# One kernel, four edits: a fourth staging place for expert weights, a scalar-column multiply, row sums moved to ScalarE, and fewer tiles turned by TensorE

## Chip, cores and metric

One core of a Trainium2 chip. The metric is the device time of one execution, in microseconds; lower is better. Three runs of the kernel before took 351.7, 349.71 and 351.37 us, median 351.37.

## What is computed

The reference, cut to what matters (x is 32 x 64 x 512, so 2048 rows of 512; 8 experts, 2 per row):

```python
w = weights[conditions]
c = jnp.einsum('bct,bcd->bdt', x, w)
h = c * lax.rsqrt(mean(c * c, -1) + 1e-6) * rms_weight      # 2048 rows
probs = softmax(h @ router_w);  topv, topi = top_k(probs, 2);  topv /= sum(topv)
moe = sum over the two chosen experts e of topv_e * ((silu(h @ w_gate[e]) * (h @ w_up[e])) @ w_down[e])
sh  = (silu(h @ sw_gate) * (h @ sw_up)) @ sw_down
out = x + moe + sh
```

## The kernel before, in words

Every matrix product of the expert part is made of three fp16 products (high x high, high x low, low x high), so weights, h and the gated activation a are each split into a high fp16 half and a low one, after scaling by a power of two taken from a maximum or a sum of magnitudes.

There are NT = 16 tiles of 128 rows. First the 16 condition products are made and normalised to h (high and low, one `h` place per tile; tiles 0 to 9 lie in the room of later weights, 10 to 15 in the tensor `h`), stored to HBM as `h_rows`, and turned by DMA into `hT`. Then one loop of N = 55 steps runs on all engines, each with its own instruction queue in order:

- steps 0 to 7: the shared expert on tiles 0 to 7 of h. Beside them the rows are routed: choice of two experts (`choose`, step 1), order of the experts (step 2), one-hot marks (steps 3, 4), the inversion by TensorE (`invert`, step 5), from which VectorE makes the slot tables (`slot_tables`, L861, step 5) that the gathers need, and the step tables (L831);
- steps 8 to 46 (R0 = 8, NR = 39, R1 = 47): routed tiles. GpSimd gathers 128 rows of `h_rows` into one of four ring places (L583) at its step t-4, the tile is turned, the step's expert is applied, and the result is scattered to `y_rows` (L590);
- steps 47 to 54: the shared expert on the other 8 tiles, while the routed results come back (L451) and are combined (L604 on GpSimd, L917 and L919 on VectorE).

What each engine does in step t: TensorE `gate_up(t)` (L1160, 12 matmuls), `fold`/`spread` of an expert's maxima where due (L1247, L1252), `down(t-2)` (L1203, 6 matmuls), `transpose_a(t-1)` (L1185), and `turn_rows(t+2)` (L1175, eight 128x128) if that tile is TensorE's. ScalarE: `silu_gate(t)` (L1016), weight sums (L994) and high halves (L1000, L1006) where due, `take_y(t-2)` (L1047), `scale_rows(t)` (L1023), `a_high(t-1)` (L1030), and `lift_rows(t+2)` (L1036), the copy of a tile that TensorE turned. VectorE: `gated(t)`, which is the gate product (L879), the row maximum of |a| (L882), q (L884), r (L886) and the y scale (L888 or L891), then the expert scales (L699 to L732) where due, `a_low(t-1)` (L896), the low halves of weights (L741, L750). SyncE issues the DMA transposes (`turn_rows(t+3)`, L427, one queue with everything else that it issues), expert loads (three transfers of 512 KB, L401 to L403), stores of the shared results (L432) and the loads of the sums (L443).

Which tiles TensorE turns: every second routed one, 19 of 39 (L313). An expert's weights go to one of ST = 3 staging places (`s = n % ST`). Experts 1 to 3 are loaded at SyncE's step 1, expert n > 3 at step `down_low_at(n - 3) + 2`, behind a wait for the low halves of expert n - 3 (L391 to L403); ScalarE's `weight_sums(n, 0)` waits for all three transfers (L987) at step need(n) - 9, with need(n) = 8 + 4(n - 1), TensorE folds the maxima at need(n) - 6. From step need(n) on, TensorE waits for expert n's low halves (L1155), whichever expert the step then uses.

Of the kernel before, what the change touches and what calls it, by code (L numbers as in the profile page):

```python
# [6 lines left out]
ALU = mybir.AluOpType  # L7
# [7 lines left out]
P = 128  # L15
# [13 lines left out]
def adaln_moe_kernel(nc, x, cond, cond_w, rms_w, router_w, w_gate, w_up, w_down, s_gate, s_up, s_down, out):  # L29
# [31 lines left out]
    with ExitStack() as ctx:  # L61
# [19 lines left out]
        h = sb("h", [P, HL, 2 * D], F16)  # L81
        one_hot_row = h[:, :, :].rearrange("p s d -> p (s d)")[:, 0:TOP * NT * P].rearrange("p (m s) -> p m s", s=P)
# [11 lines left out]
        bd = sb("bd", [P, 8, P])  # L94
# [19 lines left out]
        mhalf = sb("mhalf", [P, 2])  # L114
        small_max = sb("small_max", [P, 2])
# [60 lines left out]
        late = h[:, 4:HL, :].rearrange("p s d -> p (s d)").bitcast(F32)  # L176
# [52 lines left out]
        stage_loaded = [sem(f"stage_loaded{s}") for s in range(ST)]  # L229
# [50 lines left out]

        def loads_of(n):

            return n // ST + (1 if n % ST else 0)
# [29 lines left out]
        def turned_by_pe(t):  # L313

            return R0 <= t < R1 and (t - R0) % 2 == 1
# [24 lines left out]

        def p_max(n):

            return pT if n < 1 else pC[0]
# [5 lines left out]
        def h_tile(i):  # L349

            return h_early[:, i] if i < HE else h[:, i - HE]
# [26 lines left out]
        def _(sp):  # L378
# [12 lines left out]
            def load_expert(n):  # L391

                s = n % ST
                if n >= ST:
                    sp.wait_ge(gu_lo_ready, n - ST + 1)
                    sp.wait_ge(dn_lo_ready, n - ST + 1)
# [4 lines left out]
                sp.dma_start(stage[:, s:s + 1, 0:DC * F], gate).then_inc(stage_loaded[s], 16)  # L401
                sp.dma_start(stage[:, s:s + 1, DC * F:GU], up).then_inc(stage_loaded[s], 16)
                sp.dma_start(stage[:, s:s + 1, GU:WE], down).then_inc(stage_loaded[s], 16)  # L403
# [6 lines left out]
            def store_h(b):  # L410

                source = h_early[:, 2 * b:2 * b + 2, :] if 2 * b < HE else h[:, 2 * b - HE:2 * b - HE + 2, :]
# [61 lines left out]
            for t in range(N):  # L474
# [148 lines left out]
        def _(dve):  # L623
# [67 lines left out]
            def down_max(n):  # L691
# [3 lines left out]
                else:  # L695
                    dve.wait_ge(stage_loaded[n % ST], 48 * loads_of(n))
# [622 lines left out]
```

## Time and profile before

| | |
|---|---|
| median of the runs | 351.37 us |
| the profiled execution | 349.41 us, span 347.7 us, mean granted TensorE clock 0.935 |
| TensorE matmul | 283.4 us busy, 82% |
| VectorE | 223.7 us, 64% |
| ScalarE | 194.9 us, 56% |
| GpSimd | 138.1 us, 40% |
| shares of the chain that ended last | PE 56%, VectorE 16%, DMA 10%, issue 7%, ScalarE 6% |

The span runs from the first to the last instruction; the profiled execution's own time holds 1.7 us beyond it. Times in the traces are microseconds from the start of the span, and a row of the timeline names start, duration, engine, line, operation, what it writes and reads, how often, and in brackets the idle time before it with what ended it.

### The profile page before, as it was taken

The numbers are of one execution on the slowest core, as the hardware profiler recorded it, in microseconds if no ns is written. First come the engines' busy times: TensorE is split into PE (matmuls) and PEld (weight loads), VectorE is DVE, ScalarE is ACT, GpSimd is POOL, SyncE is SP. The second block draws the span as 40 slices with busy tenths as digits, with TensorE's granted clock in tenths as the row PEclk, the third lists the DMA queues.
The fourth block names the chain that finished last, engine by engine and source line by source line (L and its number), as shares of the span: only waits on it lengthen the run. The fifth ranks groups of instructions, "written<-read, shape, count | busy, mean of one in ns | idle before, by whom it ended". The sixth has DMA issues, their size and how long they took to land.

```text
span 347.7 us, 5883 instructions
## 1 busy us (share of the span) xinstructions
PE 283.4 (82%) x1570; PEld 143.1 (41%) x1570; DVE 223.7 (64%) x655; ACT 194.9 (56%) x377; POOL 138.1 (40%) x149
## 2 busy tenths in 40 slices
PE   1548868876749794999999998999999999998450
PEld 0213434433324352555455554555555554554110
DVE  4246766897954683777777777776533334458897
ACT  1368644444461746787888858767555554344600
POOL 4487310151520722444444624444444322209640
PEclk9998889888988998999999999999999999999965
DMA  6988899495631199887777576445587897299965
GB/s 228 310 227 157 129 159 359 155 390 190 167 107 32 35 310 149 215 204 212 217 196 243 141 274 158 128 132 151 145 254 223 207 237 151 71 295 315 387 261 212
DMA packets 71839, 70.68 MB, mean 203 GB/s; under 512 B 50683, under 2 KB 50683, under 8 KB 71809
## 3 DMA queue, kind: packets, MB, share of 16 engines
q1 hardware_dynamic: 65056, 53.00, 55.5%
q0 software_dynamic: 6752, 17.31, 16.6%
q8 instruction: 15, 0.25, 0.3%
q14 instruction: 16, 0.12, 0.1%
HBM read 41.72 MB, written 20.71 MB: 180 GB/s over the span
## 4 chain that ended last, share of the span: by engine, by line
PE 56%; DVE 16%; DMA 10%; issue 7%; ACT 6%; SPq 2%; POOL 1%; ACTq 0%; DVEq 0%; POOLq 0%
PE pG L1160 32%; PE pY L1203 17%; DMA stage<-in_L_ffn_w_down_dram 5%; DVE stage L919 4%; PE pT L1185 3%; DMA cw<-in_L_cond_weights_dram,cond_idx 3%; PE pL L1175 2%; PE pC L1124 2%; DVE a L879 1%; DMA W<-W 1%; DVE amax L882 1%; DVE h L851 1%; ACT aT L1030 1%; DMA cond_i<-in_itok_B_dram 1%; DVE aT L896 1%
## 5 line engine op out<-in xcount | busy, mean ns | idle before, releaser
L1160 PE MATMUL pG<-W,ring 128*128 (+1 forms) x564 | 130.9, 382 | 4.7 <-issue 3.7
L1203 PE MATMUL pY<-W,aT 128*128 (+1 forms) x330 | 86.9, 403 | 17.7 <-DVE aT L896 17.0
L1160 PEld LDWEIGHTS pG<-W,ring 128*128 128x128 f16 x564 | 55.0, 99 | 61.8 <-issue 5.6
L590 POOL DMA_INDIRECT y_rows<-y,to_rows x39 | 39.5, 1013 | 95.5 <-ACT y L1047 95.5
L1203 PEld LDWEIGHTS pY<-W,aT 128*128 128x128 f16 x330 | 32.1, 101 | 59.2 <-issue 16.5
L896 DVE TENSOR_TENSOR aT<-pT,aT 128x256 f16<-128x256 f32 x55 | 23.3, 424 | 44.3 <-ACT aT L1030 43.5
L1047 ACT ACTIVATE y<-pY,y_scale 128x512 f32<-128x512 f32 x47 | 32.2, 685 | 32.5 <-PE pY L1203 31.1
L583 POOL DMA_INDIRECT ring<-h_rows,from_rows x39 | 42.8, 1096 | 18.7 <-issue 18.6
L1023 ACT ACTIVATE a_scaled<-a,r 128x256 f32<-128x256 f32 x55 | 27.6, 502 | 24.5 <-DVE r L886 23.6
L879 DVE SCALAR_TENSOR_TENSOR a<-pG,h,silu 128x256 f32<-128x256 f32 x39 | 18.8, 481 | 26.3 <-ACT silu L1016 26.1
L1016 ACT ACTIVATE silu<-pG,h 128x256 f32<-128x256 f32 x39 | 18.4, 472 | 24.6 <-PE pG L1160 24.6
L741 DVE SCALAR_TENSOR_TENSOR W<-stage,row_scl,W 128x512 f16<-128x512 f32 x36 | 26.7, 750 | 6.1 <-ACT W L1000 6.1
L1000 ACT ACTIVATE W<-stage,row_scl 128x512 f16<-128x512 f32 x36 | 25.4, 716 | 7.7 <-DVE row_scl L726 7.7
L994 ACT ACTIVATE W<-stage 128x1024 f16<-128x1024 f32 x18 | 18.9, 1051 | 14.4 <-DMA stage<-in_L_ffn_w_down_dram 9.8
L1160 PE MATMUL pG<-W 128*128 128x512 f16 x96 | 26.2, 431 | 0.6 <-DVE W L741 0.6
L573 POOL TENSOR_TENSOR y<-y,W 128x512 f32<-128x512 f32 x8 | 10.1, 1262 | 40.1 <-ACT y L1047 39.9
L1185 PEld LDWEIGHTS pT<-ident,a_scaled 128*128 128x128 f32 x110 | 21.9, 199 | 9.3 <-issue 2.4
L882 DVE TENSOR_REDUCE amax<-a 128x1 f32<-128x256 f32 x55 | 23.1, 420 | 1.9
L604 POOL TENSOR_TENSOR W<-W 128x512 f32<-128x512 f32 x12 | 17.6, 1489 | 15.8 <-ACT W L1074 15.8
L1185 PE MATMUL pT<-ident,a_scaled 128*128 128x128 f32 x110 | 22.7, 290 | 0.0
L1030 ACT ACTIVATE aT<-pT 128x256 f16<-128x256 f32 x55 | 20.2, 368 | 1.5 <-PE pT L1185 1.5
L1036 ACT ACTIVATE ring<-pL 128x1024 f16<-128x1024 f16 x19 | 19.3, 1018 | 0.0
(179 smaller groups left out, 320.8 us busy)
## 6 DMA issues: line engine op xcount, KB each, us to landing
W<-y_rows SPq DMA_DIRECT2D x16, 512.0 KB, 9.0
W<-in_x_dram SPq DMA_DIRECT2D x8, 512.0 KB, 4.7
stage<-in_L_ffn_w_gate_dram SPq DMA_DIRECT2D x8, 512.0 KB, 4.7
stage<-in_L_ffn_w_up_dram SPq DMA_DIRECT2D x8, 512.0 KB, 6.1
stage<-in_L_ffn_w_down_dram SPq DMA_DIRECT2D x8, 512.0 KB, 7.9
out_dram<-stage SPq DMA_DIRECT2D x16, 256.0 KB, 2.1
h_rows<-W SPq DMA_DIRECT2D x5, 512.0 KB, 5.8
base<-y SPq DMA_DIRECT2D x8, 256.0 KB, 4.1
```

The lines of the kernel that those rows point to most:

```text
L583: g_.indirect_dma_start(out=rows[:, s, :], out_offset=None, in_=h_rows, in_offset=IndirectOffsetOnAxis(ap=from_rows[:, t - R0:t - R0 + 1], ...
L590: g_.indirect_dma_start(out=y_rows, out_offset=IndirectOffsetOnAxis(ap=to_rows[:, t - R0:t - R0 + 1], axis=0), in_=y[:, t % RING, :], in_o ...
L741: ins = v.scalar_tensor_tensor(gu_chunk(W[:, n, 1, 0:GU], c), gu_chunk(stage[:, n % ST, 0:GU], c), row_scl[:, n % 2, c:c + 1], gu_chunk(W[ ...
L882: v.tensor_reduce(amax[:, k:k + 1], a[:, k, :], AX.X, ALU.max, apply_absolute_value=True).then_inc(row_scales, 1)
L896: v.tensor_tensor(aT[:, t % 2, 1, :], a_bank(t), aT[:, t % 2, 0, :], ALU.subtract).then_inc(alo_ready, 1)
L1000: sc.activation(gu_chunk(W[:, n, 0, 0:GU], c), gu_chunk(stage[:, n % ST, 0:GU], c), ACT.Copy, scale=row_scl[:, n % 2, c:c + 1]).then_inc(g ...
L1023: sc.activation(a_scaled[:, t % 2, :], a[:, t % 2, :], ACT.Copy, scale=r[:, t:t + 1]).then_inc(as_ready, 1)
L1030: sc.activation(aT[:, t % 2, 0, :], a_bank(t), ACT.Copy).then_inc(ahi_ready, 1)
L1047: sc.activation(y[:, s, :], pY[t % 2][:, :], ACT.Copy, scale=y_scale[:, t:t + 1]).then_inc(y_ready, 1)
L1160: ins = t_.matmul(pG[t % 2][:, :].rearrange("p (m f) -> p m f", m=2), rows_of(t)[:, u * DC + c, :], gu_chunk(W[:, e, w, 0:GU], c), start=( ...
L1185: ins = t_.transpose(a_bank(t)[:, c * P:(c + 1) * P], chunks[:, c, :], ident[:, :])
L1203: ins = t_.matmul(pY[t % 2][:, :], aT[:, t % 2, u, c * P:(c + 1) * P], W[:, e, w, GU + c * D:GU + (c + 1) * D], start=(c == 0 and m == 0), ...
```

## The change

- A fourth staging place `stage3` lies over the places of h, the diagonals `bd` and the one-hot rows, all dead by then; `h`, `bd` share one tensor, and tiles 10 to 15 of h sit two places further round. Experts 4 and 8 use it (`slot_of`). Expert 4 is loaded at SyncE's step 5, before tile 8's transpose, behind waits for the condition products and the inversion; expert n > 4 at step `down_low_at(n - 4) + 2`; the sums' loads start four steps earlier, behind expert 7's low halves.
- TensorE turns the routed tiles with t % 4 == 3 (9 tiles), SyncE's transposes the other 30.
- The y scale is one `tensor_scalar` with a scalar column in place of `tensor_tensor`.
- For the 16 shared tiles the row maximum on VectorE becomes a sum of magnitudes on ScalarE (`row_sum`), after `take_y(t-2)` and before `scale_rows(t)`; for experts 1 and 2 the down maximum on VectorE becomes a sum on ScalarE (`down_sum`) right after `weight_sums(n, 1)`.

```diff
+        h_and_bd = sb("h_and_bd", [P, HL + 2, 2 * D], F16)
+        h = h_and_bd[:, 0:HL, :]
+        bd = h_and_bd[:, HL:HL + 2, :].rearrange("p s d -> p (s d)").bitcast(F32).rearrange("p (k t) -> p k t", t=P)
+        stage3 = h_and_bd[:, 2:HL + 2, :].rearrange("p s d -> p (s d)").bitcast(F32)
...
+        def slot_of(n):
+
+            return (0, 1, 2, 0, 3)[n] if n < 5 else slot_of(n - ST - 1)
...
-            return R0 <= t < R1 and (t - R0) % 2 == 1
+            return R0 <= t < R1 and t % RING == 3
...
-            return h_early[:, i] if i < HE else h[:, i - HE]
+            return h_early[:, i] if i < HE else h[:, (i - HE + 2) % HL]
...
-                s = n % ST
-                if n >= ST:
-                    sp.wait_ge(gu_lo_ready, n - ST + 1)
-                    sp.wait_ge(dn_lo_ready, n - ST + 1)
+                s = slot_of(n)
+                if n == 3:
+                    sp.wait_ge(gu_lo_ready, 1)
+                    sp.wait_ge(dn_lo_ready, 1)
+                if n == 4:
+                    sp.wait_ge(cond_done, NT)
+                    sp.wait_ge(inverse_ready, 1)
+                if n > 4:
+                    sp.wait_ge(gu_lo_ready, n - ST)
+                    sp.wait_ge(dn_lo_ready, n - ST)
...
-                    sp.wait_ge(gu_lo_ready, NE)
-                    sp.wait_ge(dn_lo_ready, NE)
+                    sp.wait_ge(gu_lo_ready, NE - 1)
+                    sp.wait_ge(dn_lo_ready, NE - 1)
...
+                if t + 3 == R0:
+                    load_expert(4)
                 if R0 <= t + 3 < N and not turned_by_pe(t + 3):
                     turn_rows(t + 3)
-                for n in range(ST + 1, NE):
-                    if t == down_low_at(n - ST) + 2:
+                for n in range(5, NE):
+                    if t == down_low_at(n - ST - 1) + 2:
                         load_expert(n)
                 for g in range(4):
-                    if t == down_low_at(E) + 2 + 2 * g:
+                    if t == down_low_at(E - 1) + 2 + 2 * g:
                         load_sums(g)
...
-                dve.wait_ge(a_ready, t + 1)
-                v.tensor_reduce(amax[:, k:k + 1], a[:, k, :], AX.X, ALU.max, apply_absolute_value=True).then_inc(row_scales, 1)
+                if routed_step(t):
+                    dve.wait_ge(a_ready, t + 1)
+                    v.tensor_reduce(amax[:, k:k + 1], a[:, k, :], AX.X, ALU.max, apply_absolute_value=True).then_inc(row_scales, 1)
...
-                if not routed_step(t):
-                    v.tensor_tensor(y_scale[:, one], q[:, one], unscale[:, 1, 0:1], ALU.mult).then_inc(row_scales, 1)
-                else:
-                    u = slice(t - R0, t - R0 + 1)
-                    v.tensor_tensor(y_scale[:, one], q[:, one], step_scale[:, scales_of(t) - 1, 1, u], ALU.mult).then_inc(row_scales, 1)
+                v.tensor_scalar(y_scale[:, one], q[:, one], down_scale(t), None, ALU.mult).then_inc(row_scales, 1)
...
-                    if t == sums_at(n, 1):
+                    if n > 2 and t == sums_at(n, 1):
                         down_max(n)
...
+            def down_sum(n):
+
+                sc.activation(W[:, n, 0, GU:WE], staged(n)[:, GU:WE], ACT.Abs, accum_out=mx[:, n % 2, 2:3]).then_inc(dmax_ready, 1)
+
+            def row_sum(t):
+
+                act.wait_ge(a_ready, t + 1)
+                sc.activation(row_junk[:, :], a[:, t % 2, :], ACT.Abs, accum_out=amax[:, t % 2:t % 2 + 1]).then_inc(row_scales, 1)
...
                 if 2 <= t < R1 + 2:
                     take_y(t - 2)
+                if t < N and not routed_step(t):
+                    row_sum(t)
                 if t < N:
                     scale_rows(t)
...
                     if t == sums_at(n, 1):
                         weight_sums(n, 1)
+                        if n <= 2:
+                            down_sum(n)
```

## Rows read from the trace of the kernel before

**Rows 1.** Table of stretches: stretch, its length, busy time and instructions by engine, PEclk, DMA

```profile
215.00:285.00 70.00, 70.00 (x389) 37.02 (x387) 37.07 (x121) 43.01 (x81) 30.17 (x30) 1.00 0.67 185
```

**Rows 2.** The chain that ended last, in order of time: start, us, what

```profile
273.21 2.59 PE pG L1160 x12
...
277.77 2.59 PE pG L1160 x12
...
290.11 2.59 PE pG L1160 x12
```

**Rows 3.** Timeline of all engines, where the routed pace breaks

```profile
127.55 2.75 PE L1160 MATMUL pG<-W,ring 128*128 x12
...
132.20 1.06 ACT L994 ACTIVATE W<-stage 128x1024 f16<-128x1024 f32 x1 [5.32 <-DMA stage<-in_L_ffn_w_down_dram]
...
135.19 2.74 PE L1203 MATMUL pY<-W,aT 128*128 x6 [4.89 <-DVE aT L896]
...
138.15 2.92 PE L1160 MATMUL pG<-W,ring 128*128 x12
...
210.12 1.47 PE L1203 MATMUL pY<-W,aT 128*128 x6 [1.35 <-DVE aT L896]
```

**Rows 4.** Timeline of all engines, shared steps 5 to 7 and the start of step 8

```profile
82.41 0.27 PE L1247 MATMUL pC<-ident,mx 128*3 128x128 f32 x1 [3.08 <-issue]
...
83.53 0.20 DVE L864 COPY slot_mark<-pL 128x39 f32<-128x39 f32 x1
...
85.61 0.69 ACT L1047 ACTIVATE y<-pY,y_scale 128x512 f32<-128x512 f32 x1 [4.72 <-PE pY L1203]
...
96.75 0.27 PE L1247 MATMUL pC<-ident,mx 128*3 128x128 f32 x1 [2.93 <-DVE mx L699]
...
100.52 0.69 ACT L1047 ACTIVATE y<-pY,y_scale 128x512 f32<-128x512 f32 x1 [2.82 <-PE pY L1203]
...
101.77 1.02 ACT L1036 ACTIVATE ring<-pL 128x1024 f16<-128x1024 f16 x1
...
105.12 4.05 PE L1160 MATMUL pG<-W,ring 128*128 x12 [3.69 <-issue]
```

**Rows 5.** Timeline of all engines: gathers, SyncE's issues, and the start of step 25

```profile
119.06 1.01 POOL L583 DMA_INDIRECT ring<-h_rows,from_rows  x1 [0.16 <-issue]
...
122.37 0.35 SPq L401 DMA_DIRECT2D stage<-in_L_ffn_w_gate_dram  x1
...
124.97 15.78 SPq L427 DMA_TRANSPOSE ring<-ring  x2
...
192.27 2.75 PE L1160 MATMUL pG<-W,ring 128*128 x12
...
199.17 1.02 POOL L583 DMA_INDIRECT ring<-h_rows,from_rows  x1 [0.31 <-issue]
```

**Rows 6.** DMA issues, median us to landing: whole run (two rows), then 124 to 126 us

```profile
ring<-h_rows,from_rows POOLq DMA_INDIRECT x39, 4.0
...
ring<-ring SPq DMA_TRANSPOSE x20, 3.4
...
ring<-ring SPq DMA_TRANSPOSE x1, 12.8
```

**Rows 7.** Timeline of VectorE in step 53

```profile
320.81 0.42 DVE L882 TENSOR_REDUCE amax<-a 128x1 f32<-128x256 f32 x1
```

**Rows 8.** Groups of instructions by line and shape: busy us, mean ns, idle before

```profile
L1023 ACT ACTIVATE a_scaled<-a,r 128x256 f32<-128x256 f32 x55 | 27.6, 502 | 24.5 <-DVE r L886 23.6
...
L994 ACT ACTIVATE W<-stage 128x1024 f16<-128x1024 f32 x18 | 18.9, 1051 | 14.4 <-DMA stage<-in_L_ffn_w_down_dram 9.8 <-DMA stage<-in_L_ffn_sw_gate_dram 4.6
...
L891 DVE TENSOR_TENSOR y_scale<-q,h 128x1 f32<-128x1 f32 x39 | 5.5, 141 | 0.0
L888 DVE TENSOR_TENSOR y_scale<-q,unscale 128x1 f32<-128x1 f32 x16 | 4.9, 309 | 0.0
...
L994 ACT ACTIVATION_READ_ACCUMULATOR W<-stage 128x1 f32 x18 | 3.4, 191 | 0.0
```

More of the change, by code:

```diff
@@ L175, in adaln_moe_kernel @@
         expert = sb("expert", [P, NR], I32)
-        late = h[:, 4:HL, :].rearrange("p s d -> p (s d)").bitcast(F32)
+        late = h[:, 0:2, :].rearrange("p s d -> p (s d)").bitcast(F32)
         is_at = late[:, 0:E * NR].rearrange("p (e t) -> p e t", t=NR)
@@ L228, in adaln_moe_kernel @@
         routed = sem("routed")
-        stage_loaded = [sem(f"stage_loaded{s}") for s in range(ST)]
+        stage_loaded = [sem(f"stage_loaded{s}") for s in range(ST + 1)]
         wsum_ready = sem("wsum_ready")
@@ L279, in adaln_moe_kernel, with staged @@
         block = ctx.enter_context(nc.Block())
+        def slot_of(n):
+            return (0, 1, 2, 0, 3)[n] if n < 5 else slot_of(n - ST - 1)
         def loads_of(n):
-            return n // ST + (1 if n % ST else 0)
+            return 1 if n < 5 else 2
+        def staged(n):
+            return stage[:, slot_of(n), :] if slot_of(n) < ST else stage3
         def need(n):
@@ L400, in load_expert @@
                 down = w_down.rearrange("e (p c) d -> p e (c d)", c=FC)[:, e, :]
-                sp.dma_start(stage[:, s:s + 1, 0:DC * F], gate).then_inc(stage_loaded[s], 16)
-                sp.dma_start(stage[:, s:s + 1, DC * F:GU], up).then_inc(stage_loaded[s], 16)
-                sp.dma_start(stage[:, s:s + 1, GU:WE], down).then_inc(stage_loaded[s], 16)
+                sp.dma_start(part[:, :, 0:DC * F], gate).then_inc(stage_loaded[s], 16)
+                sp.dma_start(part[:, :, DC * F:GU], up).then_inc(stage_loaded[s], 16)
+                sp.dma_start(part[:, :, GU:WE], down).then_inc(stage_loaded[s], 16)
             def turn_h(i):
@@ L740, in gate_up_low @@
                 dve.wait_ge(gu_hi_ready, DC * n + c + 1)
[L741 removed]
+                ins = v.scalar_tensor_tensor(gu_chunk(W[:, n, 1, 0:GU], c), gu_chunk(staged(n)[:, 0:GU], c),
                                              row_scl[:, n % 2, c:c + 1], gu_chunk(W[:, n, 0, 0:GU], c),
@@ L749, in down_low @@
                 dve.wait_ge(dn_hi_ready, n + 1)
-                v.scalar_tensor_tensor(W[:, n, 1, GU:WE], stage[:, n % ST, GU:WE], scl[:, n % 2, 1:2], W[:, n, 0, GU:WE],
+                v.scalar_tensor_tensor(W[:, n, 1, GU:WE], staged(n)[:, GU:WE], scl[:, n % 2, 1:2], W[:, n, 0, GU:WE],
                                        ALU.mult, ALU.subtract).then_inc(dn_lo_ready, 1)
@@ L993, in weight_sums @@
                 half = slice(m * DC * F, (m + 1) * DC * F)
-                sc.activation(W[:, n, 0, half], stage[:, n % ST, half], ACT.Abs, accum_out=mx[:, n % 2, m:m + 1]).then_inc(wsum_ready, 1)
+                sc.activation(W[:, n, 0, half], staged(n)[:, half], ACT.Abs, accum_out=mx[:, n % 2, m:m + 1]).then_inc(wsum_ready, 1)
+            def down_sum(n):
[3 more added lines that the diff above has]
+                sc.activation(row_junk[:, :], a[:, t % 2, :], ACT.Abs, accum_out=amax[:, t % 2:t % 2 + 1]).then_inc(row_scales, 1)
             def gate_up_high(n, c):
@@ L999, in gate_up_high @@
                 act.wait_ge(wsum_ready, 2 * n + 2)
-                sc.activation(gu_chunk(W[:, n, 0, 0:GU], c), gu_chunk(stage[:, n % ST, 0:GU], c), ACT.Copy,
+                sc.activation(gu_chunk(W[:, n, 0, 0:GU], c), gu_chunk(staged(n)[:, 0:GU], c), ACT.Copy,
                               scale=row_scl[:, n % 2, c:c + 1]).then_inc(gu_hi_ready, 1)
@@ L1005, in down_high @@
                 act.wait_ge(wscale_ready, n + 1)
-                sc.activation(W[:, n, 0, GU:WE], stage[:, n % ST, GU:WE], ACT.Copy, scale=scl[:, n % 2, 1:2]).then_inc(dn_hi_ready, 1)
+                sc.activation(W[:, n, 0, GU:WE], staged(n)[:, GU:WE], ACT.Copy, scale=scl[:, n % 2, 1:2]).then_inc(dn_hi_ready, 1)
             def silu_gate(t):
```

17 lines of the change are left out of this document (9 added, 8 removed).

## The prediction

> **What bounds the kernel now.** I read the table of stretches first [rows 1]. From 215 to 285 us TensorE is busy for all 70.00 us at granted clock 1.00 while ScalarE has 43.01: TensorE sets the pace there. The question is where it doesn't. Next, the chain in order of time [rows 2]: a step in which TensorE also turns rows takes 4.56 us (277.77 less 273.21), and the three steps from there to 290.11, none with a turned tile, 4.11 each. At 290.11 starts step 47, the first shared tile after the routed ones. Third, the timeline where the pace breaks [rows 3]. Step 12 starts at 127.55 and step 13 at 138.15. ScalarE sat 5.32 us until expert 4's down weights had landed, then took the y copy, the scaled rows and the high half of a; TensorE stood 4.89 us. The same wait in small (expert 8) shows as 1.35 us at 210.12. Fourth, the shared steps 5 to 8 [rows 4]: TensorE stands before 82.41, before 96.75 and 3.69 us before 105.12, so there the pace is the chain ScalarE, VectorE, ScalarE, and the clock falls: the twelve matmuls of step 8 take 4.05 us for the 2.75 of the 127.55 row.
>
> **The change part by part.** Step t means the loop step of each engine.
>
> *Fourth staging place.* Expert 4's load no longer waits for expert 1's low halves; it leaves at SyncE's step 5, once the inversion is done (about 83.5 us), and lands in a stretch with few transfers. Experts 5 to 8 are issued four steps earlier. Both waits of [rows 3] should end. What is lost there: step 12 to 13 is 10.6 us against 4.56, so 6.0; the half-clock start of step 13 is in the 138.15 row (2.92 for 2.75) and adds 0.2 to 0.3; expert 8's is 1.35. Sum 7.7 us gained. Issuing the three transfers costs SyncE 1.3 us, covered by its waiting for gathered rows. The sums' loads come four steps earlier too; nothing waits for them. The remapped places of h, the diagonals and the tables move addresses, not work: nothing.
>
> *Fewer tiles turned by TensorE.* 19 become 9 (11, 15, ... 43). Each saves 0.45 us where TensorE is the pace [rows 2]. Of the ten, tile 9's turn is in the stretch before step 8, tile 13's in step 11: 0.45. In steps 12 to 46, 16 turns become 8: 3.6 us. ScalarE also loses ten copies of 1.02 us like the one at 101.77 [rows 4]; only tile 9's is in a chain, counted below.
>
> *Ten more transposes on SyncE's queue.* This is the price. A transpose normally lands 3.4 us after issue, but the one issued at 124.97, behind expert 4's load (first part at 122.37), took 12.8, so landed at 137.8, 15.4 us after the load's start [rows 5, 6]. In the new order tile 13's transpose comes first, then expert 5's load, then tile 14's transpose. The gather of tile 13 was issued at 119.06; with the 2.1 us shift found below, 121.2. It lands in 4.0 [rows 6]; 1.2 to issue the transpose, 1.2 to read the expert number: the load leaves at about 127.8. Tile 14's transpose then lands up to 15.4 us later, at 143.2. Step 14 is due at 138.1 (127.55 + 2.1 - 0.45 + two steps of 4.45). So it is on time (by the 3.4 us row) or up to 5.1 us late; I take 2.5, the middle: the old crowd held two base stores and the bunched gathers after a stall, this one fewer of them but the same load. For the transposes behind the loads of experts 6 to 8 (tiles 17, 21, 25) I go by the steady pace: the gather of tile t leaves 6.9 us into step t-5 (199.17 against 192.27 [rows 5]). For tile 16 that is 6.9 us into step 11, the transpose 4 later, the load 2.4 after that, at 13.3; tile 17 is due six steps of 4.35 us after step 11's start, at 26.1: 12.8 us after the load's start. It is late only if the bad landing of 15.4 recurs. I take none, and keep 2.6 us each for a rival.
>
> The Trainium skill (VectorE: DVE Perf Modes, sections The three transpose paths and Rules for kernel authors) advises TensorE for turning a 128x128 block when PSUM will do as the destination, and has the DMA path as several times slower; that speaks against this part. By rows a turn by TensorE costs 0.45 us of the pacing engine and one by DMA none unless late, so this part would cost time only if the lateness passed 4.05 us in all.
>
> *Row sums of the 16 shared tiles on ScalarE.* VectorE's maximum takes 0.42 us [rows 7]. No row shows this shape with an accumulator: a 128x256 activation is 502 ns, a 128x1024 one with accumulator 1051 and its read 191 [rows 8]. So 0.50 to 0.69; I take 0.6, near the sum with the small overlap of read and activation. That alone is 0.2 us a tile. What counts more is the place: on ScalarE the sum stands behind the y copy of tile t-2, which waits for TensorE's down matmuls, and on VectorE everything after the gate now waits for the sum. In step 5 [rows 4]: the slot tables began at 83.53, while the y copy came at 85.61. Now they wait for it. Worked forward: shifts of 0.2 in step 1, 0.4 in step 2 and 0.6 in step 4; expert 1's down sum moves to ScalarE and is done at 81.4, so the fold comes at 81.5 for 82.41, down matmuls end 84.9, y copy 85.6, sum 86.2, slot tables from 86.7, so the first gather leaves 3 us later. Step tables end at 91.6, the gate of step 6 and its sum at 92.6, the scale chain of expert 1 about 95.0; ScalarE then does the gate-up halves, expert 2's sum and now its down sum (1.25 us more), so the fold that was at 96.75 comes at 98.8. From there: down matmuls at half clock, y copy 102.6 (was 100.52), sum +1.0, the copy of tile 9 gone -1.0, and step 8 starts at 107.2 for 105.12: 2.1 us lost. Bounds: 0, if the earlier fold carries through and the sum hides, and 4.
>
> In steps 47 and 48 the sum also stands behind a y copy, where the chain has some 0.7 us to spare: 0.3 us lost. From step 52 on VectorE is the pace and the sum is in its loop (gate, sum, two scalars, scaled rows, high half, low half): 0.2 us in three steps. With 0.0 to 2.0 as bounds I take 0.9 for the tail.
>
> *y scale by a scalar column.* Same count, 0.14 us before; it runs while VectorE would wait for ScalarE's a. Nothing; if that cover were gone, some 0.06 us in each of 55.
>
> **Sum.** +2.1 - 0.45 - 7.7 - 3.6 + 2.5 + 0.9 = -6.25 us. The profiled execution took 349.4 us (span 347.7), 2 us under the median of 351.4; on it the sum gives 343.2, on the median 345.1. I predict 345.
>
> **Rivals.**
> 1. *No transpose is late and the sums partly hide.* For it: most landings are 3.4 us. Against: the 12.8. Without the 2.5 us it is 342.6, without the 2.1 too, 340.5.
> 2. *Slower: the transposes behind weight loads arrive late each time.* Place: SyncE's queue, tiles 14, 17, 21, 25. Price: 5.1 us plus about 1.5 for the half clock afterwards (4.05 for 2.75 [rows 4]) at 14, and 2.6 plus 1.5 at each of the other three: 18.9 in place of 2.5, so 361.5. It decides once the lateness in all passes 8.75 us, 2.2 a load. For it: three turns of four now sit in the queue that carries the loads. Against: some 13 us between load and due time against the usual 10.5.
> 3. *The change doesn't do what it says:* expert loads are early but ScalarE's waits come back at another one, since each load shares the transfer engines with more transposes. Then the 7.7 us stay and tile 14 isn't late: 350.3. Against: expert 5's load lands at some 137, its sum is due in step 15, 5 us later.
> 4. *VectorE was really held by the y scale.* The 16 shared ones take 309 ns in the mean, the 39 routed ones 141 [rows 8]; the long ones fell beside a GpSimd operation. 16 x 168 ns is 2.7 us. If they are free now and on the path: 342.4. Against: behind a long one the next VectorE operation, the low half of a, would have waited for ScalarE until nearly the same time. The Trainium skill (SBUF — State Buffer, section Who interferes with whom) says that a VectorE instruction with two SBUF inputs contends with a GpSimd one reading SBUF; the 309 against 141 agrees.
>
> **How the numbers follow.** My forecast 0.50, rival 1 0.22, rival 2 0.10, rival 3 0.10, rival 4 0.08. The forecast's own range is 342.5 to 348 (lateness 0.2 to 5.1, step 8 and tail by their bounds). To 8 in 10 it must take in rivals 1 and 4 and most of rival 3: 340.5 to 351. A measurement of this kernel can tell about 0.5%, 1.8 us. Faster than 349.6: the forecast, rivals 1 and 4, 0.80. Within: rival 3 and a bit of rival 2, 0.11. Slower: the rest, 0.09.
>
> **What would show it.** Right: expert 4's transfers issued near 84 us, no ScalarE wait of microseconds for stage data in the routed steps; 9 copies from pL; most steps of 4.11; a TensorE wait for a DMA transpose at step 14 only; step 8 starting 1 to 3 us later, with VectorE's q waiting for ScalarE's sum just after a y copy; step 47 near 280 to 283. Wrong: step 8 at or before 105 (the sums cost nothing), TensorE waiting for ring rows at several steps (rival 2), or ScalarE still standing for stage data after step 12 (rival 3).

## The result: 1.5% slower, where 1.8% faster was forecast

| | before | after |
|---|---|---|
| median of four runs | 351.26 us | 355.56 us (351.43 to 355.94) |
| the profiled execution | 349.41 us, span 347.7 | 355.52 us, span 353.8 |
| mean granted TensorE clock | 0.935 | 0.931 |

The ratio is 1.0149, with a 95% interval of 1.009 to 1.0207: 3 to 7 us slower. Every ratio goes by the faster runs alone, those within 1.5% of the fastest of their kernel, while the medians in the tables are of all runs, and the profiles of stage_only, sums_only, after_dve_max, after_gap and after_again are of slower runs. The forecast was 345.0, the range ended at 351.0, and slower by over 0.5% had a chance of 0.09.

I cut the spans at the starts of TensorE's gate_up matmuls of some steps (us between them; after_again is the kernel after once more). Every later reading goes by this table. Its first two columns also show the scatter of single profiles: before step 14 kernels with the same code differ by 1 to 2 us.

```
                  0 to 8  8 to 12  12 to 14  14 to 15  15 to 34  34 to 47  47 to end
before             58.1    22.4      15.3      4.2       87.1      55.7      57.7
after              59.9    23.3      15.7      6.3       86.0      56.6      57.6
after_again        61.0    23.1      15.3      6.2       86.7      59.6      58.6
stage_only         60.2    22.8      10.6      4.2       85.8      55.7      57.7
turns_only         58.0    22.9      18.5      4.2       87.4      54.4      56.8
sums_only          62.9    23.3      15.3      4.2       87.1      55.7      58.5
sums_first         58.5    23.7      16.2      4.2       86.4      55.7      58.1
after_pe_half      62.2    23.7       9.7      4.2       86.2      55.7      58.5
after_gap          60.1    23.6      10.0      4.2       86.1      59.5      58.6
late_fourth        58.7    22.8      11.2      4.2       85.8      54.7      57.7
gap_all            58.1    22.4       9.9      4.2       85.9      54.4      57.8
gap_half           60.0    22.5       9.7      4.2       85.9      55.7      57.7
gap_all_again      59.6    22.2      10.1      4.2       85.9      54.4      57.7
low_first_fourth   60.0    22.7      10.6      4.2       90.8      54.4      57.7
```

**Where TensorE stood.** The timeline of TensorE in the kernel after, steps 12 to 15:

```profile
131.56 2.75 PE L1194 MATMUL pG<-W,ring 128*128 x12
135.66 1.47 PE L1237 MATMUL pY<-W,aT 128*128 x6 [1.35 <-DVE aT L917]
...
137.19 2.75 PE L1194 MATMUL pG<-W,ring 128*128 x12
...
147.25 4.87 PE L1194 MATMUL pG<-W,ring 128*128 x12 [5.34 <-DMA ring<-ring]
...
153.59 2.75 PE L1194 MATMUL pG<-W,ring 128*128 x12
```

Two things are to be seen. Step 12 to 13 is 5.63 us where it was 10.6 [rows 3]: the fourth staging place took ScalarE's wait for expert 4 away. One step later the same loss is back under another name: the rows of tile 14 were not there for 5.34 us, and the twelve matmuls after that pause took 4.87 us for 2.75, so that step 14 lasted 6.34 us. The table of waits names the releaser for the whole run (us in all, times, longest):

```profile
DVE q L909 <- ACT row_junk L1024: 17.2, 16, 4.1
...
PE pG L1194 <- DMA ring<-ring: 7.0, 3, 5.3
```

No ScalarE wait for an expert's stage data is left in it. **Why tile 14 was late** stands in the timeline of SyncE's queue, and in the table of DMA issues from 131 to 136 us (KB each, us from issue to landing):

```profile
129.71 1.29 SPq L449 DMA_TRANSPOSE ring<-ring  x1
132.34 0.35 SPq L423 DMA_DIRECT2D stage<-in_L_ffn_w_gate_dram  x1
...
133.75 0.42 SPq L454 DMA_DIRECT2D base<-y  x1
134.27 12.82 SPq L449 DMA_TRANSPOSE ring<-ring  x2
```

```profile
stage<-in_L_ffn_w_gate_dram SPq DMA_DIRECT2D x1, 512.0 KB, 4.4
stage<-in_L_ffn_w_up_dram SPq DMA_DIRECT2D x1, 512.0 KB, 6.4
stage<-in_L_ffn_w_down_dram SPq DMA_DIRECT2D x1, 512.0 KB, 8.0
base<-y SPq DMA_DIRECT2D x1, 256.0 KB, 11.0
...
ring<-ring SPq DMA_TRANSPOSE x1, 12.9
```

Expert 5's 1.5 MB and a 256 KB store went into the queue 1.9 us ahead of tile 14's transpose, and each lands after the one before. So the transpose issued at 134.27 landed at 147.1, and TensorE began at 147.25. The landing is the 12.8 of [rows 6] once more, counted from a later start. The Trainium skill (DMA: Bandwidth & Descriptors, section Queues, rings and completion order) says that each of the DMA engines takes one queue's descriptors in ring order; by that rule a small transfer starts behind the large ones ahead of it, and the landings of 4.4, 6.4, 8.0, 11.0 and 12.9 us agree.

The chain that ended last shows it twice more, where the loads of the sums (L465, into the stage's room) stand ahead of a transpose (start, us):

```profile
134.27 12.86 DMA ring<-ring
...
241.70 10.97 DMA ring<-ring
262.79 8.12 DMA ring<-ring
```

```profile
252.80 2.76 PE L1194 MATMUL pG<-W,ring 128*128 x12 [0.67 <-DMA ring<-ring]
...
271.04 1.25 PE L1194 MATMUL pG<-W,ring 128*128 x5 [0.94 <-DMA ring<-ring]
```

**The shared steps.** The same timeline, steps 5 and 6, beside [rows 4]:

```profile
85.87 0.69 ACT L1077 ACTIVATE y<-pY,y_scale 128x512 f32<-128x512 f32 x1 [1.62 <-PE pY L1237]
86.45 0.41 ACT L1024 ACTIVATE row_junk<-a 128x256 f16<-128x256 f32 x1
86.76 0.19 ACT L1024 ACTIVATION_READ_ACCUMULATOR row_junk<-a 128x1 f32 x1
86.98 0.15 DVE L909 TENSOR_SCALAR q<-amax 128x1 f32<-128x1 f32 x1 [3.09 <-ACT row_junk L1024]
87.36 0.19 DVE L888 COPY slot_mark<-pL 128x39 f32<-128x39 f32 x1
...
99.57 0.37 PE L1281 MATMUL pC<-ident,mx 128*3 128x128 f32 x1 [5.92 <-ACT W L1019]
```

VectorE sat 3.09 us until a sum that itself takes 0.6 us had come after the y copy. The slot tables begin at 87.36 (were at 83.53; forecast 86.7), the fold comes at 99.57 (forecast 98.8), step 8 at 108.3 (forecast 107.2). Step 0 began 1.4 us later in this profile, so the shifts that are the change's own are near the forecast ones.

**The steady stretch.** TensorE's table of stretches from 215 to 285 us was all busy [rows 1]; it no longer is:

```profile
215.00:285.00 70.00, 67.40 (x350) 34.98 (x350) 40.24 (x123) 40.99 (x80) 30.79 (x30) 1.00 0.87 207
```

### The profile page after: what moved, and what is told of

Its sections match the earlier page's. It is cut to its first block, busy times and chain, and to the rows that moved or that the text cites. A ratio compares the mean times of both kernels' runs of the same rounds, so it can differ in the third digit from the quotient of the medians.

```text
span 353.8 us, 5729 instructions
## 1 busy us (share of the span) xinstructions
PE 278.2 (79%) x1490; PEld 138.1 (39%) x1490; DVE 214.8 (61%) x637; ACT 196.2 (55%) x403; POOL 136.8 (39%) x149
## 4 chain that ended last, share of the span: by engine, by line
DVE 30%; PE 30%; DMA 14%; ACT 12%; issue 12%; POOL 1%; ACTq 0%; DVEq 0%; POOLq 0%
PE pG L1194 18%; DMA ring<-ring 9%; PE pY L1237 8%; DVE stage L940 4%; DVE a L903 3%; DMA cw<-in_L_cond_weights_dram,cond_idx 3%; DVE amax L907 2%; ACT aT L1060 2%; ACT W L1030 2%; PE pC L1158 2%; DVE W L774 2%; DVE mx L723 2%; DVE h_and_bd L875 2%; DVE W L765 1%; DVE r L911 1%
## 5 line engine op out<-in xcount | busy, mean ns | idle before, releaser
L1194 PE MATMUL pG<-W,ring 128*128 (+1 forms) x564 | 134.1, 389 | 11.5 <-DMA ring<-ring 7.0
L1237 PE MATMUL pY<-W,aT 128*128 (+1 forms) x330 | 83.4, 390 | 17.7 <-DVE aT L917 16.9
L607 POOL DMA_INDIRECT ring<-h_rows,from_rows x39 | 41.0, 1052 | 21.0 <-issue 21.0
L1046 ACT ACTIVATE silu<-pG,h_and_bd 128x256 f32<-128x256 f32 x39 | 18.4, 471 | 38.1 <-PE pG L1194 38.0
L903 DVE SCALAR_TENSOR_TENSOR a<-pG,h_and_bd,silu 128x256 f32<-128x256 f32 x39 | 18.8, 481 | 32.7 <-ACT silu L1046 32.6
L1030 ACT ACTIVATE W<-stage,row_scl 128x512 f16<-128x512 f32 x28 | 19.6, 716 | 7.8 <-DVE row_scl L750 7.8
L765 DVE SCALAR_TENSOR_TENSOR W<-stage,row_scl,W 128x512 f16<-128x512 f32 x28 | 20.6, 748 | 3.8 <-ACT W L1030 3.8
L909 DVE TENSOR_SCALAR q<-amax 128x1 f32<-128x1 f32 x55 | 8.4, 154 | 18.6 <-ACT row_junk L1024 17.2
L1015 ACT ACTIVATE W<-stage 128x1024 f16<-128x1024 f32 x14 | 14.7, 1049 | 5.8 <-DMA stage<-in_L_ffn_sw_gate_dram 5.0
L553 POOL DMA_INDIRECT cw<-in_L_cond_weights_dram,cond_idx x16 | 15.9, 994 | 4.3 <-issue 4.0
```

What stands on the lines that cost most here:

```text
L607: g_.indirect_dma_start(out=rows[:, s, :], out_offset=None, in_=h_rows, in_offset=IndirectOffsetOnAxis(ap=from_rows[:, t - R0:t - R0 + 1], ...
L765: ins = v.scalar_tensor_tensor(gu_chunk(W[:, n, 1, 0:GU], c), gu_chunk(staged(n)[:, 0:GU], c), row_scl[:, n % 2, c:c + 1], gu_chunk(W[:, n ...
L903: v.scalar_tensor_tensor(a[:, k, :], pG[k][:, F:2 * F], gate_scale(t), silu[:, k, :], ALU.mult, ALU.mult).then_inc(a_ready, 1)
L1030: sc.activation(gu_chunk(W[:, n, 0, 0:GU], c), gu_chunk(staged(n)[:, 0:GU], c), ACT.Copy, scale=row_scl[:, n % 2, c:c + 1]).then_inc(gu_hi ...
L1194: ins = t_.matmul(pG[t % 2][:, :].rearrange("p (m f) -> p m f", m=2), rows_of(t)[:, u * DC + c, :], gu_chunk(W[:, e, w, 0:GU], c), start=( ...
L1237: ins = t_.matmul(pY[t % 2][:, :], aT[:, t % 2, u, c * P:(c + 1) * P], W[:, e, w, GU + c * D:GU + (c + 1) * D], start=(c == 0 and m == 0), ...
```

## The experiments

The letters in the expectations are theories, told where they first stand. Ratios are to the kernel before in the same job, with 95% intervals.

**1. Each part alone, on the kernel before.**

```diff
stage_only: the kernel after, with
-            return R0 <= t < R1 and t % RING == 3
+            return R0 <= t < R1 and (t - R0) % 2 == 1
 and the maxima and the old y scale back on VectorE
turns_only: the kernel before, with
-            return R0 <= t < R1 and (t - R0) % 2 == 1
+            return R0 <= t < R1 and t % RING == 3
sums_only: the kernel before, with row_sum and down_sum on ScalarE
y_only: the kernel before, with the scalar column
```

> The fourth staging place alone; TensorE turns every second routed tile, maxima and y scale as before. Theory A (the loss comes from transposes that land late behind weight loads, and from the row sums): the waits for expert data end, with few transposes in the queue nothing new comes, so 5 to 8 us faster than before, 343 to 346; step 12 to 13 takes 4.5 to 5 us. Rival B (loads issued earlier crowd the transfer engines whoever turns the tiles): TensorE waits for ring rows near step 14 here too, and the time is within 2 us of before.

> Only the turning changed: 9 tiles by TensorE, 30 by DMA, three staging places. Theory A: expert loads stay where they were, so the wait at step 13 stays, and more transposes stand in the queue behind loads: 350 to 356, no gain although TensorE has 10 turns less to do; steps 14 to 33 keep about 18.0 us per four, since ScalarE and VectorE pace them. Rival C (the turn of 0.45 us is really saved wherever a tile isn't late): 347 to 348.

> Only the row sums of the 16 shared tiles and the down sums of experts 1 and 2 moved to ScalarE. Theory A: VectorE's q waits for ScalarE's sum behind the y copy, step 8 starts 2 to 3 us later, the tail is nearly unchanged: 353 to 355. Rival D (what VectorE is spared pays for it): 350 to 352.

> Only the y scale by a scalar column. Theory A: the long ones beside GpSimd's adds are gone but lay in ScalarE's shade; 351 within 1 us. Rival E (they held the shared steps): 1.5 to 3 us faster.

| | us, median | before | ratio |
|---|---|---|---|
| stage_only | 344.84 | 349.33 | 0.9918 (0.9868 to 0.9969) |
| turns_only | 352.10 | 349.33 | 1.0126 (0.9983 to 1.0269) |
| sums_only | 354.91 | 349.33 | 1.0207 (1.0084 to 1.0331) |
| y_only | 351.20 | 349.33 | 1.0125 (1.0017 to 1.0233) |

By the ratios the differences are -2.9, +4.4, +7.2 and +4.4 us. Their sum, +13, can't be set against the +5.2 of the whole change: all four stand on one set of runs of before, whose mean here is 347.3 us against 348.3 to 350.1 beside the later kernels, so all four may be too high alike. Staging is the one part that gains. Three parts cost or look so, the turns among them, whose interval still holds 1. In turns_only steps 12 to 14 took 18.5 us for 15.3 and steps 34 to 47 54.4 for 55.7: a loss where a load is in the queue, and a gain of 1.3 us late in the routed part alone. The loss is not a late transpose here. Tile 13's transpose, which waits for its gathered rows, now stands ahead of expert 4's load, so the load left 1.1 us before step 12 began (at 128.52) and not 5.2 us before it as in [rows 5], and ScalarE waited 6.82 us for the 5.32 of [rows 3]:

```profile
127.39 0.35 SPq L401 DMA_DIRECT2D stage<-in_L_ffn_w_gate_dram  x1
...
134.98 1.06 ACT L994 ACTIVATE W<-stage 128x1024 f16<-128x1024 f32 x1 [6.82 <-DMA stage<-in_L_ffn_w_down_dram]
```

**2. Take one part out of the change, or move what it is blamed for.** The change issues expert 5's load at SyncE's step 10, between the transposes of tiles 13 and 14, and the others' at 13, 17 and 21. after_gap issues them at 11, 15, 19 and 23: a step later, or two, right behind a transpose and where the next tile (15, 19, 23, 27) is TensorE's own, so that no transpose follows at once. sums_first puts the row sum ahead of the y copy.

```diff
after_pe_half: as in stage_only, every second tile turned by TensorE, all else as after
after_dve_max: row_sum and down_sum taken back to VectorE, all else as after
after_gap:
-                    if t == down_low_at(n - ST - 1) + 2:
+                    if t == 4 * n - 9:
                         load_expert(n)
sums_first: sums_only with
+                    row_sum(t)
                 if 2 <= t < R1 + 2:
                     take_y(t - 2)
-                    row_sum(t)
```

> The changed kernel with TensorE turning every second routed tile again. Theory A (late transposes): step 13 to 14 falls from 10.06 us to 4.7 to 5.5, the four steps from 14 to 33 stay near 18.0 us since ScalarE and VectorE pace them, steps 34 to 47 lose 0.45 for each of four more turns but win back the two late ones (0.8 and 1.1): 4 to 8 us faster than the changed kernel, step 47 less step 8 about 179 (changed: 187.9). Rival B (early loads crowd whatever the turning): step 14 still late.

> The changed kernel with the row maxima and down maxima back on VectorE. Theory A: step 8 less step 0 comes back by 1 to 3 us (from 59.9), step 8 less step 7 from 17.4 to about 14.5, the rest with its late transposes at steps 14, 37 and 41 stays: 352 to 354. Rival D (the sums cost nothing): as the changed kernel, 355.5.

> The changed kernel with the loads of experts 5 to 8 issued one or two steps later, just before the tile that TensorE turns, so that the next transpose in the queue stands a step further off. Theory A (order in SyncE's queue is what made tile 14 late): no TensorE wait for ring rows at step 14, and no y copy waiting for a base store behind the load, 13 to 14 takes 4.5 to 5.5, so 4 to 6 us faster than the changed kernel, near 350. Rival F (the transfer engines are simply full, wherever the load stands): another step near 15 to 17 is late by as much.

> The kernel before with the sums on ScalarE, as in the run of the sums alone, but the row sum of tile t ahead of the y copy of tile t-2 in ScalarE's order. Theory A (the place behind the y copy is the cost, not the sum itself): VectorE's wait for the sum falls from some 17 us in all to under 6, and step 8 less step 7 to 15 or 16 from 18.6: 2 to 4 us faster than the sums behind the y copy. Rival G (ScalarE's added work is the cost): no faster.

| | us, median | before | ratio |
|---|---|---|---|
| after_pe_half | 348.51 | 349.81 | 0.9953 (0.9921 to 0.9985) |
| after_dve_max | 350.08 | 349.81 | 0.9887 (0.9832 to 0.9942) |
| after_gap | 349.05 | 349.81 | 0.9979 (0.9940 to 1.0019) |
| sums_first | 349.72 | 349.81 | 1.0016 (0.9973 to 1.0060) |

after_pe_half settles the turns: with nothing changed but who turns the tiles, the kernel goes from 1.0149 to 0.9953, 2.0% or 7 us. With tile 13 turned by TensorE, expert 5's load there left at 128.72, 5.2 us before step 12 began; in the kernel after, behind tile 13's transpose, it left at 132.34, 0.8 us after step 12 began. after_gap shows that it is the place in the queue, not the number of transposes: it has all 30 of them, the wait at step 14 is gone (step 13 to 14 is 4.56 us for 10.06), and the ratio is 0.9979. SyncE's timeline of after_gap:

```profile
130.62 1.74 SPq L449 DMA_TRANSPOSE ring<-ring  x1
133.95 0.35 SPq L423 DMA_DIRECT2D stage<-in_L_ffn_w_gate_dram  x1
...
143.38 2.75 SPq L449 DMA_TRANSPOSE ring<-ring  x2
```

Tile 14's transpose now goes out at 130.62, ahead of the load, and the next transpose leaves 9.4 us behind the load's first part. Steps 34 to 47 still took 59.5 us, as the sums' loads were left where they were: TensorE stood 3.70 us for a transpose at step 41. after_dve_max kept its late transposes (step 13 to 14 is 9.46 us), and its single runs lie between 344.5 and 360.4 us; the ratio stands for the three lowest of ten, so nothing rests on it.

sums_first gets back what sums_only lost (ratio 1.0016 for 1.0207), with the same work on the same engines. The wait in its table of waits is the smaller for it (18.7 us in sums_only, with a longest of 4.4):

```profile
DVE q L886 <- ACT row_junk L1005: 9.6, 16, 1.0
```

**3. Build the better version.** late_fourth is stage_only, with TensorE turning every fourth tile only from step 36 on. gap_all turns every fourth tile throughout, keeps maxima and y scale as they were, has the experts' loads where after_gap has them, and the sums' loads at SyncE's steps 35, 39, 43 and 45 in place of 33, 35, 37 and 39: the first two again just ahead of a tile of TensorE's, the third behind the last transpose of a routed tile, the fourth among those of the shared tiles. stage_y tells the y scale apart, after_again repeats the change.

```diff
late_fourth:
+            return R0 <= t < R1 and (t % 2 == 1 if t < 36 else t % RING == 3)
gap_all:
+            return R0 <= t < R1 and t % RING == 3
...
+                    if t == 4 * n - 9:
                         load_expert(n)
...
-                    if t == down_low_at(E - 1) + 2 + 2 * g:
+                    if t == (35, 39, 43, 45)[g]:
                         load_sums(g)
```

> The fourth staging place with maxima and y scale as before, TensorE turning every second tile up to tile 35 and every fourth after it. Theory H (fewer turns pay only where TensorE alone sets the pace, from step 34 on, and only if no transpose is late): four turns less, 1.8 us under the staging alone (which was 4.5 under before) if none is late, 0 if two are late as at steps 37 and 41 of the changed kernel. Rival C (a turn is 0.45 anywhere) says the same here, but was to have shown 3.6 us more in the run of the turns alone.

> Every fourth tile by TensorE, fourth staging, maxima and y scale as before, and all big loads (experts 5 to 8 and the sums) put just before the tile that TensorE turns. Theory A: no late transpose anywhere, 5 to 7 us under before, a little under the staging alone. Rival F (engines full): some step of 13 to 17 or 37 to 45 late by 3 us or more, and the time at or above the staging alone.

> The staging alone plus the y scale by a scalar column. The y scale alone had measured 1.9 us slower in few runs, where its trace shows 0.19 us for 0.14 and no new wait. Theory: it is nothing, 4 to 5 us under before as the staging alone. Rival J (it costs 2 us through VectorE's loop with ScalarE in the expert steps): 2 to 3 us under before, with the four steps from 14 to 33 at 18.2 or more instead of 18.0.

> The changed kernel once more, in more runs beside before. Expected: 3 to 5 us over before, with a wide spread, since the transposes behind loads land differently from run to run.

| | us, median | before | ratio |
|---|---|---|---|
| late_fourth | 345.76 | 350.51 | 0.9862 (0.9826 to 0.9899) |
| gap_all | 342.78 | 350.51 | 0.9807 (0.9754 to 0.9860) |
| stage_y | 345.74 | 350.51 | 0.9863 (0.9805 to 0.9920) |
| after_again | 357.36 | 350.51 | 1.0160 (1.0094 to 1.0227) |

gap_all has no late tile and the staging gain, and is 1.9% faster than before (1.0% when it was run again, in part 4). late_fourth is no faster than stage_y; in its profile steps 34 to 47 took 54.7 us for 55.7, and TensorE waited 0.56 us for tile 14. stage_y is as fast as staging alone within either interval, so the scalar column costs nothing that can be measured there. y_only stands against that, with 1.0125 and an interval that lies above 1; it is from four runs, shares the low runs of before named in part 1, and in its profile ScalarE waited 12.1 us for down weights (9.8 in [rows 8]), which is the staging's matter. after_pe_half and stage_y differ by the two kinds of sums alone: 0.9953 against 0.9863, 3.2 us, or 0.8 to 5.5 by the two intervals together.

**4. Does the turn pay at all?** gap_half is gap_all with every second tile turned by TensorE.

```diff
gap_half:
-            return R0 <= t < R1 and t % RING == 3
+            return R0 <= t < R1 and (t - R0) % 2 == 1
```

> As the kernel with all big loads in the gaps, but with TensorE turning every second tile. Theory K (the turns of TensorE pay only from step 34 on): 1.5 to 2.5 us slower than with every fourth, all of it in steps 34 to 47, and the same 18.0 to 18.1 us per four steps from 14 to 33. Rival C (0.45 us anywhere): 4 us slower.

> The kernel with all big loads in the gaps once more, beside its pair with every second tile by TensorE: 6 to 9 us under before, as in its first run.

gap_half took 344.31 us, gap_all_again 344.26, for 348.35: ratios 0.9880 (0.9817 to 0.9943) and 0.9898 (0.9843 to 0.9954). Steps 14 to 34 took 90.2 us in the profiles of both, steps 34 to 47 55.7 and 54.4. So in the profiles ten turns less are worth 1.3 us, all behind step 34, and that is below what four runs of each can tell. The pair of part 6, which differs by the same ten turns, has twelve runs of each: 347.89 and 349.88 us, 1.0 to 2.7 us by the scatter of the runs. Four steps of the stretch before take 18.0 to 18.1 us either way. From the starts of steps 16, 17, 18, 19 and 20: 4.28, 4.56, 4.22, 4.97 with two turns, 4.73, 4.56, 4.22, 4.53 with one. A step gives some 0.45 and its neighbour takes it back.

**5. Is it the bulk of the weight work?** light_half and light_fourth are gap_half and gap_all in which, for experts 3 to 8, each weight sum on ScalarE reads 256 of its 1024 columns and the down maximum on VectorE 128 of 1024; the other columns are left out.

```diff
+                half = slice(m * DC * F, (m + 1) * DC * F if n < 3 else m * DC * F + F)
...
+                v.tensor_reduce(mx[:, n % 2, 2:3], staged(n)[:, GU:WE if n < 3 else GU + P], AX.X, ...
```

> Every second tile by TensorE, loads in the gaps, and for experts 3 to 8 most of the columns left out of the weight sums on ScalarE (256 of 1024) and of the down maximum on VectorE (128 of 1024). That takes 1.6 us from ScalarE and 1.0 from VectorE in each four steps. Theory K: four steps from 14 to 33 fall from 18.0 at most a little, to 17.9, since TensorE's own work is then 16.4 + 0.9 + 0.5. Rival C: the same, so only the pair tells.

> The same columns left out, every fourth tile by TensorE. Theory K (in steps 14 to 33 the loop of ScalarE and VectorE takes over as soon as TensorE has less to do): with that loop lightened four steps now take 17.4 to 17.7, 0.3 to 0.5 less than the pair with every second tile. If it is still 18.0 to 18.1 the loop is not what holds them, and something else is.

One run each: 342.08 and 341.84 us. Four steps take 17.9 us in both, steps 14 to 34 89.3 in both. The expectation that the saved turn would come back fell. What the pair left is the step that TensorE waits in. Once in four steps it stands before the down matmuls until VectorE's low half of a is done, 0.44 us in gap_all and 0.27 in light_fourth, and not at all in gap_half and light_half (timeline of gap_all):

```profile
204.44 1.47 PE L1236 MATMUL pY<-W,aT 128*128 x6 [0.44 <-DVE aT L920]
```

In the kernel after it is this step (timeline, step 24 to 25):

```profile
194.12 2.75 PE L1194 MATMUL pG<-W,ring 128*128 x12
...
194.49 0.15 DVE L740 TENSOR_SCALAR mxc<-pC 128x1 f32<-128x1 f32 x1
...
196.10 0.50 DVE L750 TENSOR_SCALAR row_scl<-rms,scl 128x4 f32<-128x4 f32 x1
196.23 0.42 DVE L756 SCALAR_TENSOR_TENSOR h_and_bd<-h_and_bd,unscale 128x39 f32<-128x39 f32 x2
196.80 0.42 DVE L917 TENSOR_TENSOR aT<-pT,aT 128x256 f16<-128x256 f32 x1
...
197.37 1.53 PE L1237 MATMUL pY<-W,aT 128*128 x6 [0.50 <-DVE aT L917]
```

and the same place in the kernel before, which I could have read ahead of the forecast:

```profile
169.49 0.61 PE L1175 MATMUL pL<-ident,ring 128*128 128x128 f16 x8
...
169.81 0.15 DVE L716 TENSOR_SCALAR mxc<-pC 128x1 f32<-128x1 f32 x1
...
172.13 0.42 DVE L896 TENSOR_TENSOR aT<-pT,aT 128x256 f16<-128x256 f32 x1
...
172.69 1.47 PE L1203 MATMUL pY<-W,aT 128*128 x6
```

Once an expert VectorE makes its scales, twelve kinds of small operation in a row of some 2.2 us (194.49 to 196.65), between the reciprocal and the low half of a for which the down matmuls wait. TensorE's turned tile, at 169.49, lay beside that row. Before, the low half was done at 172.55 and TensorE went on at 172.69 without standing; after, with no turn in that step, it stood 0.50 us.

**6. Move the low half ahead of the scales.** The swap is made in gap_all and in gap_half, in steps 11, 15, ... 31. (Where the expectation says of their loads that they are a step earlier, read a step or two later, as told in part 2.)

```diff
-                    if t == fold_at(n) + 1:
+                    if t == fold_at(n) + 1 and t <= R0:
                         weight_scale(n)
                 if 1 <= t <= N:
                     a_low(t - 1)
+                for n in range(1, NE):
+                    if t == fold_at(n) + 1 and t > R0:
+                        weight_scale(n)
```

> The best version so far (four staging places, every fourth routed tile turned by TensorE, maxima on VectorE, loads a step earlier), with one swap in VectorE's order: in the steps 11, 15, 19, 23, 27 and 31 the low half of a is taken before the twelve small operations that make an expert's scales, not after them. Theory L: the turn saved in steps 14 to 33 was given back because these operations stand between ScalarE's aT (done at 202.57 in that version's profile) and the low half (203.88), and the down matmuls wait for the latter; with a turned tile TensorE had 0.45 us more to do in that step and covered it. Then the steps of 4.73 us become 4.1 to 4.3, four steps take 17.4 to 17.6 us in place of 18.05, step 34 starts 2.2 to 3.2 us earlier than without the swap, and the time is about 340 to 342. Rival M: another loop of VectorE and ScalarE (the scales come 0.45 us later, and ScalarE's high halves and the gate behind them) is as long: four steps stay at 17.9 to 18.05 and the time at 343 to 344.

> The same swap with every second routed tile turned by TensorE. Theory L: TensorE had the cover here, so nothing changes: four steps take 18.0 to 18.05 us and step 34 starts as without the swap; the other kernel of this job is 2 to 3.5 us faster than this one, where without the swap the two were alike. Rival M: the two are alike here too.

They took 347.89 us, ratio 0.9955 (0.9925 to 0.9985), and 349.88, ratio 1.0026 (0.9992 to 1.0061): both worse than without the swap. Half of theory L held: the step of 4.73 us became 4.11. The next one went from 4.56 to 6.16, so four steps take 19.0 in place of 18.05. The timeline of low_first_fourth, step 17:

```profile
153.71 0.48 DVE L750 TENSOR_SCALAR row_scl<-rms,scl 128x4 f32<-128x4 f32 x1
...
154.22 0.72 ACT L1036 ACTIVATE W<-h_and_bd,row_scl 128x512 f16<-128x512 f32 x1 [0.91 <-DVE row_scl L750]
154.42 1.28 DVE L774 SCALAR_TENSOR_TENSOR W<-stage,scl,W 128x1024 f16<-128x1024 f32 x1
...
155.62 0.48 DVE L903 SCALAR_TENSOR_TENSOR a<-pG,h_and_bd,silu 128x256 f32<-128x256 f32 x1
...
158.34 1.47 PE L1239 MATMUL pY<-W,aT 128*128 x6 [1.43 <-DVE aT L920]
```

The scales come later, ScalarE's next high half waits 0.91 us for them, VectorE's gate product stands behind the low half of the down weights until 155.62, and the low half of a is late by 1.43 us one step on. Wherever the row of scales stands, something that TensorE needs stands behind it. That the cost of this row is what holds four steps at 18.0 is the reading that fits all these runs; a version in which the row is shorter, or on an engine with room, wasn't tried, and so it isn't shown.

## Why the prediction was wrong, step by step

- **"Fewer tiles turned by TensorE ... Each saves 0.45 us where TensorE is the pace": failed.** I read the pace from steps 43 to 47 [rows 2], where no weights are prepared, and carried it to steps 12 to 46. In steps 14 to 34 TensorE with a turn less stood 0.44 us for VectorE's low half of a (gap_all), and four steps took 18.0 us as before. Of the 3.6 us forecast, 1.3 came, all behind step 34 (gap_all against gap_half).
- **"Ten more transposes on SyncE's queue": the mechanism was right, the size was not.** I took 2.5 us, the middle of 0 to 5.1. It was the far end and beyond: 5.34 us of waiting at step 14 and 2.1 more in the matmuls after it, against 0.2 to 0.3 that I had put down for such a restart elsewhere. Both ends lay in my rows (the 12.8 in [rows 6], 4.05 for 2.75 in [rows 4]); rival 2 had them, the forecast did not. The loads ahead of it were the same 1.5 MB as in the row of 12.8, and that row should have been taken, not the middle.
- **"The sums' loads come four steps earlier too; nothing waits for them": failed.** Nothing waits for the loads, but transposes queue behind them: steps 34 to 47 took 56.6 and 59.6 us in the two profiles of the change, for 54.4 without a late tile.
- These three together are after against after_pe_half: 1.0149 against 0.9953, some 7 us lost, where I had 4.05 gained less 2.5, 1.55 gained. That is most of the miss. Rival 2 named the place, but not its extent: of the transposes behind the loads of experts 6 to 8, TensorE waited for one alone, 0.67 us at step 25 of after_again; the late ones were at step 14 and behind the loads of the sums. The lateness in all in the profile of the kernel after, 7.0 us of waits and 2.1 in slow matmuls, passed the 8.75 at which that rival was to decide, yet its 361.5 was reached by a single run of after_again (361.85).
- **Staging, -7.7: direction right, size off.** The wait for expert 4 is gone, and steps 12 to 14 take 10.6 us for 15.3, steps 15 to 34 1.3 less: 6.0 in the profiles, and by the ratios 2.9 (1.1 to 4.6) in stage_only and 4.8 (2.8 to 6.8) in stage_y. Step 12 to 13 kept 5.1 to 5.6 us of its 10.6, not 4.56: TensorE waits there for the low half of a, 0.86 us in stage_only and 1.35 in the kernel after. Why the runs give less than the profiles stays open.
- **Row sums, +2.1 and +0.9 in the tail: the mechanism held** (the place behind the y copy), as sums_first shows, and in the whole change the size too. The two kinds of sum cost 3.2 us in after_pe_half against stage_y, and alone 7.2 (2.9 to 11.6 by the interval). The tail showed nothing in the first profile of the change, but over the table it does: the five profiles with the sum behind the y copy have a mean of 61.2 us in steps 0 to 8 and 58.4 from step 47 on, the eight without a sum on ScalarE 59.1 and 57.6.
- **y scale, nothing: right** as far as stage_y can tell. Each one takes 195 ns now, routed and shared, for 141 and 309 before [rows 8].

```profile
L912 DVE TENSOR_SCALAR y_scale<-q,h_and_bd 128x1 f32<-128x1 f32 x39 | 7.6, 194 | 0.0
...
L912 DVE TENSOR_SCALAR y_scale<-q,unscale 128x1 f32<-128x1 f32 x16 | 3.1, 195 | 0.0
```

With measured terms the sum reads -4.8 us (staging with the new y scale, stage_y), +3.2 (the sums, after_pe_half against stage_y) and +6.9 (turns and queue, after against after_pe_half), where I had -7.7, +3.0 and -1.55. The three are steps of one chain of ratios (0.9863, 0.9953, 1.0149), so they add up to the +5.2 of the whole by themselves: that splits the miss among the parts and doesn't test the split.

## What to carry to other kernels

A queue that is served in order has a schedule like any engine's: before a large load is issued, look at which small transfer is next behind it and how soon that one is due. Here one or two steps' difference in the place of four loads was worth 1.7% (after_gap against after). Work taken from the engine that looks like the bound pays only in those steps where no other chain is as long, so read the pace in each stretch that the saving is claimed for, and look at what the removed work lay beside. On engines that run in order, where an operation stands matters more than how long it takes: sixteen sums of 0.6 us, with the down sums of two experts, cost 2.1% in sums_only, behind the y copy, and 0.2%, within the noise, ahead of it.

## What was not expected of the hardware

- A pause of TensorE of 5.3 us was followed by matmuls at little over half the pace: twelve took 4.87 us for 2.75, the next twelve 2.75 again. The granted clock had fallen within the pause, to the lower of its two levels (0.50, which is 1.2 GHz), and from 152 us on it was 1.00 (2.4 GHz). Step 8's twelve matmuls, 5.30 us after standing 4.53, ran at 0.50 too, as the first row has it:

```profile
110.00:112.00 2.00, 2.00 (x6) 0.71 (x5) 0.00 (x0) 0.00 (x0) 0.00 (x0) 0.50 0.03 8
...
142.00:147.25 5.25, 0.00 (x0) 0.00 (x1) 1.32 (x5) 2.39 (x5) 0.90 (x1) 0.76 0.94 124
147.25:149.00 1.75, 1.75 (x5) 0.72 (x6) 0.87 (x2) 0.48 (x1) 1.14 (x2) 0.50 1.04 257
...
152.00:155.00 3.00, 3.00 (x17) 1.64 (x16) 1.78 (x8) 1.91 (x5) 0.00 (x0) 1.00 1.01 353
```

- The sum of magnitudes of 128x256 on ScalarE takes 414 ns and its read 188, less than the 502 of the activation of that shape that I had as a floor [rows 8]; it writes fp16 where the other writes fp32.
- The scalar column's 195 ns is the same beside GpSimd's work as without it. The Trainium skill (SBUF — State Buffer, section Who interferes with whom) says that a VectorE instruction with at most one SBUF input, outside certain fast modes, doesn't contend with GpSimd; the 195 in both places, for 141 and 309 with two inputs, agrees with that. Five of the scalar-column ones fell beside one of GpSimd's adds or products, and four of the older kind, which are the long ones (0.42 to 1.22 us for 0.14).
